# Attention values: probabilities packed for a head pair, with the values placed by DMA

**Profiler page.** The page is one execution under the profiler, slowest core; times in us unless marked ns, Lnnn a source line. Parts: engine busy times, 40 slices in busy tenths (PEclk is TensorE's granted clock), DMA queues, the critical chain, the costliest instruction groups (busy, mean ns, idle before and its releaser), DMA issues. The chain is left out here.

```text
span 1042.5 us, 21230 instructions
## 1 busy us (share of the span) xinstructions
PE 931.5 (89%) x6722; PEld 856.3 (82%) x6723; DVE 805.6 (77%) x1840; ACT 521.1 (50%) x1191; POOL 494.9 (47%) x604
## 2 busy tenths in 40 slices
PE   6699999999999999997799999988878778888873
PEld 5699999999999999987688888876777776877873
DVE  7899999999999999886698888983656562656562
ACT  6577677777777765543555444521333331333331
POOL 4346353545445454444245455541555453455554
PEclk9699999999999999999899999999999999999997
DMA  7213232222323211211534444467899954666650
GB/s 227 70 45 100 88 100 87 77 74 81 100 88 100 85 57 48 67 55 62 177 130 155 169 172 165 151 214 247 290 316 312 302 211 159 204 207 207 209 170 14
DMA packets 108328, 150.96 MB, mean 145 GB/s; under 512 B 21830, under 2 KB 72394, under 8 KB 108240
## 3 DMA queue, kind: packets, MB, share of 16 engines
q1 hardware_dynamic: 92880, 107.60, 33.8%
q0 software_dynamic: 15360, 42.24, 10.7%
HBM read 90.19 MB, written 65.90 MB: 150 GB/s over the span
## 5 line engine op out<-in xcount | busy, mean ns | idle before, releaser
L671 POOL TENSOR_TENSOR prob<-prob,row_sum 128x616 f32<-128x616 f32 x64 | 77.9, 1218 | 142.3 <-DVE row_sum L893 142.3
L75 PE MATMUL ps_h<-w_flat,eyT_hi 128*128 x320 | 98.9, 309 | 34.3 <-DVE eyT_lo L1648 33.8
L1529 POOL DMA_INDIRECT out<-prow x80 | 78.7, 984 | 84.4 <-DVE prow L1666 65.0
L1529 POOL DMA_INDIRECT rows_scratch<-prow x80 | 78.7, 984 | 83.1 <-DVE prow L1666 61.2
L1623 ACT ACTIVATE eyT_hi<-ps_ey 128x512 fp32r<-128x512 f32 x80 | 48.2, 603 | 130.4 <-PE ps_ey L1551 89.5
L1116 POOL DMA_INDIRECT rows_scratch<-row,slot x64 | 67.7, 1058 | 75.9 <-DVE row L1367 61.3
L1666 DVE TENSOR_TENSOR prow<-ps_z,prow 128x512 f32<-128x512 f32 x80 | 54.8, 685 | 58.5 <-PE ps_z L77 31.3
L75 PEld LDWEIGHTS ps_h<-w_flat,eyT_hi 128*128 128x128 f32 x320 | 62.4, 195 | 40.8 <-issue 40.5
L76 PE MATMUL ps_h<-w_flat,eyT_hi 128*128 x320 | 91.4, 286 | 0.0
L77 PE MATMUL ps_h<-w_flat,eyT_lo 128*128 x320 | 91.0, 284 | 0.0
L75 PE MATMUL ps_s<-M_hi,xT_hi 128*128 128x308 f32 x256 | 81.9, 320 | 7.4 <-PEq L387 4.1
(11 more groups left out here) (284 smaller groups left out, 3432.1 us busy)
## 6 DMA issues: line engine op xcount, KB each, us to landing
prow<-rows_scratch SPq DMA_DIRECT2D x160, 258.0 KB
rows_scratch<-blank SPq DMA_DIRECT2D x34, 258.0 KB, 2.9
xT_raw<-in_xT SPq DMA_DIRECT2D x32, 256.0 KB, 4.5
x_tok<-in_x SPq DMA_DIRECT2D x32, 256.0 KB, 2.8
x_scratch<-x_tok SPq DMA_DIRECT2D x32, 256.0 KB, 3.1
row<-x_scratch SPq DMA_DIRECT2D x16, 512.0 KB, 3.9
x_ahead<-in_x SPq DMA_DIRECT2D x26, 256.0 KB, 4.5
w_raw<-in_W SPq DMA_DIRECT2D x16, 256.0 KB
```

The source lines that it names most:

```text
L75: nc.tensor.matmul(out, lh, rh, start=start and n == 0, stop=False)
L671: nc.gpsimd.tensor_tensor(pr, pr, row_sum[i][:, :].unsqueeze(2).broadcast_to((P, H, CK)), ALU.mult).then_inc(normed, 1)
L1529: pool.indirect_dma_start(dram, bass.IndirectOffsetOnAxis(target, 0), row[u][:, i, 0:columns], None, bounds_check=bound, oob_is_err=False) ...
```

**Timings so far.**

| | before |
|---|---|
| median of 3 runs | 1049.77 us (1049.2 to 1050.84) |
| the profiled execution's own time | 1044.22 us, span 1042.5 us |
| mean granted TensorE clock | 0.971 |
| busy, share of the span | PE 89%, DVE 77%, ACT 50%, POOL 47% |
| first 490 us, busy: PE, DVE, ACT, POOL | 468.24, 444.07, 322.17, 230.64 us |
| the rest (552.5 us), the same | 463.26, 361.50, 198.95, 264.31 us |

**Reference program.**

```python
q = (layernorm(x) @ Wq).reshape(b, n, HEADS, DIM_HEAD)
k = (context @ Wk).reshape(b, m, HEADS, DIM_HEAD)
v = (context @ Wv).reshape(b, m, HEADS, DIM_HEAD)
sim = jnp.einsum('bihd,bjhd->bhij', q, k) * SCALE
attn = jax.nn.softmax(sim, axis=-1)
out = jnp.einsum('bhij,bjhd->bihd', attn, v).reshape(b, n, HEADS * DIM_HEAD)
x = x + jnp.tanh(g_xattn[0]) * (out @ Wout + bout)
x = x + jnp.tanh(g_ffn[0]) * ffn(layernorm(x))   # 16 experts, 2 chosen, and a shared one
```

**Change tried.** The keys of two heads are packed on the partitions of one product. The first 64 keys of both heads fill 128 partitions (main). The last 13 keys of both heads stand in slots of 16 rows, three times over in 96 partitions (tail): values high with probabilities high, values low with probabilities high, values high with probabilities low. So a pair of heads takes 3 main products and 1 tail product, 16 a batch for 24. GpSimd's scaling writes that order: one instruction for the main part and three for the tail. ScalarE reads the values out of PSUM twice (high, and raw), GpSimd makes their low part, and 8 DMAs on SyncE's queue put both parts in place. make_V moves to just after the value products of the batch before.

```diff
 MPAR = DC * GB * HK
-KP = 96
+KM = 64
+KX = 16
+KT = CK - KM
+KR = 3 * 2 * KX
...
         sb, ps, sem = allocator(nc, ctx)
-        ctxb, xT, x_tok, M, PT, V = a.ctxb, a.xT, a.x_tok, a.M, a.PT, a.V
+        ctxb, xT, x_tok, M, V_main, V_tail = a.ctxb, a.xT, a.x_tok, a.M, a.V_main, a.V_tail
+        PT_main = [sb(f"PT_main_{s}", [P, 4, N], F32R) for s in ("hi", "lo")]
+        PT_tail = sb("PT_tail", [KR, 4, N], F32R)
+        V_both, V_raw = sb("V_both", [CK, 2, H, DH], F32R), sb("V_raw", [CK, H, DH])
         x1_tok = [sb(f"x1_tok{i}", [P, 2, D]) for i in range(2)]
         prob = [sb(f"prob{i}", [P, HK]) for i in range(2)]
+        in_main = [sb(f"prob_main{i}", [P, 4, 2 * KM]) for i in range(2)]
+        in_tail = [sb(f"prob_tail{i}", [P, 4, KR]) for i in range(2)]
         row_max = [sb(f"row_max{i}", [P, H]) for i in range(2)]
...
                     sp.dma_start(dram[SLOT_ROWS:ROWS, :], c.blank[:, :]).then_inc(c.blanked, 16)
+
+                def place_V(b):
+
+                    sp.wait_ge(V_lo, b + 1)
+                    wait(sp, OT_done, 2 * b)
+                    for j in range(2):
+                        sp.dma_start(f32(V_main[half(j), :, :, half(j)]), f32(V_both[0:KM, :, j::2, :])).then_inc(V_in, 16)
+                        for r, part in enumerate((0, 1, 0)):
+                            at = (2 * r + j) * KX
+                            sp.dma_start(f32(V_tail[at:at + KT, :, half(j)]), f32(V_both[KM:CK, part, j::2, :])
+                                         ).then_inc(V_in, 16)
...
                             load_x_side(sp, c, a, b + 2, par)
+                        place_V(b)
                         if not (last and q == GB - 1):
...
                     pool.wait_ge(inv_done, 2 * b + i + 1)
-                    pr = prob[i][:, :].rearrange("p (h k) -> p h k", h=H)
-                    nc.gpsimd.tensor_tensor(pr, pr, row_sum[i][:, :].unsqueeze(2).broadcast_to((P, H, CK)),
+                    wait(pool, PT_done, 4 * b + 2 * i - 2)
+                    pr = prob[i][:, :].rearrange("p (q a k) -> p q a k", q=4, a=2)
+                    scale = row_sum[i][:, :].rearrange("p (q a) -> p q a", a=2).unsqueeze(3)
+                    nc.gpsimd.tensor_tensor(in_main[i][:, :, :].rearrange("p q (a k) -> p q a k", a=2),
+                                            pr[:, :, :, 0:KM], scale.broadcast_to((P, 4, 2, KM)),
                                             ALU.mult).then_inc(normed, 1)
+                    tail = in_tail[i][:, :, :].rearrange("p q (r a k) -> p q r a k", r=3, a=2)
+                    for r in range(3):
+                        nc.gpsimd.tensor_tensor(tail[:, :, r, :, 0:KT], pr[:, :, :, KM:],
+                                                scale.broadcast_to((P, 4, 2, KT)), ALU.mult).then_inc(tails_normed, 1)
...
                                                 ALU.add).then_inc(biased, 1)
+                        pool.wait_ge(V_read, 2 * b + 2)
+                        nc.gpsimd.tensor_tensor(V_both[:, 1, :, :], V_raw[:, :, :], f32(V_both[:, 0, :, :]),
+                                                ALU.subtract).then_inc(V_lo, 1)
                         norm(b, 1)
...
                     pe.wait_ge(PT_lo, 4 * b + 4)
-                    pe.wait_ge(V_lo, b + 1)
+                    pe.wait_ge(V_in, 128 * (b + 1))
                     wait(pe, x1_done, 2 * b)
...
                         for pr in range(2):
-                            pair = 2 * k + pr
-                            last = products(nc, ps_o[k][:, pr * N:(pr + 1) * N], [
-                                (V[0][:, pair, 2 * j:2 * j + 2, :].rearrange("p a e -> p (a e)"),
-                                 V[1][:, pair, 2 * j:2 * j + 2, :].rearrange("p a e -> p (a e)"),
-                                 PT[0][:, 2 * pair + j, :], PT[1][:, 2 * pair + j, :]) for j in range(2)])
+                            pair, out = 2 * k + pr, ps_o[k][:, pr * N:(pr + 1) * N]
+                            products(nc, out, [(V_main[:, 0, pair, :], V_main[:, 1, pair, :],
+                                                PT_main[0][:, pair, :], PT_main[1][:, pair, :])], stop=False)
+                            last = nc.tensor.matmul(out, V_tail[:, pair, :], PT_tail[:, pair, :],
+                                                    start=False, stop=True)
                         last.then_inc(OT_done, 1)
...
                         wait(pe, PT_lo, 4 * b + 2 * i + j - 1)
-                        for h in range(4):
-                            lo = (4 * j + h) * CK
-                            last = nc.tensor.transpose(ps_pt[j][0:CK, h * P:(h + 1) * P], prob[i][:, lo:lo + CK],
+                        if j == 1:
+                            pe.wait_ge(tails_normed, 3 * (2 * b + i + 1))
+                        rows, probs = (P, in_main[i]) if j == 0 else (KR, in_tail[i])
+                        for pair in range(4):
+                            last = nc.tensor.transpose(ps_pt[j][0:rows, pair * P:(pair + 1) * P], probs[:, pair, :],
                                                        c.ident[:, :])
...
                         if not last:
-                            wait(pe, V_lo, 0 if first and q == 0 else b)
                             make_M_units(b, q, 0)
...
                             attend_values(b - 1)
+                        make_V(b, q % 2, 2 * H * GROUPS if last else 2 * H + 4 * b + 1)
                         scores(b, g, q, 1)
                         if not last:
+                            pe.wait_ge(V_read, 2 * b + 2)
                             make_M_units(b, q, 1)
...
                             make_K(nc, pe, c, a, b + GB + 1, (q + 1) % GB)
-                        make_V(b, q % 2, 2 * H * GROUPS if last else 2 * H + 4 * b + 3)
                         transpose_probs(b, 1)
...
-            def V_out(s):
-                return V[s][0:CK, :, 0:4:3, :]
-
-            V_bank = ps_proj[0][0:CK, :].rearrange("p (a b e) -> p a b e", a=4, b=2)
-
-            def PT_out(s, i, j):
-                return PT[s][0:CK, 4 * j:4 * j + 4, i * P:(i + 1) * P]
-
-            def PT_bank(j):
-                return ps_pt[j][0:CK, :].rearrange("p (h n) -> p h n", h=4)
+            V_bank = ps_proj[0][0:CK, :].rearrange("p (h e) -> p h e", h=H)
+
+            def PT_bank(j, rows):
+                return ps_pt[j][rows, :].rearrange("p (a n) -> p a n", a=4)
...
                 def high_PT(b, i):
-                    for j in range(2):
-                        act.wait_ge(PT_done, 4 * b + 2 * i + j + 1)
-                        high(nc, PT_out(0, i, j), PT_bank(j), PT_hi)
+                    token = slice(i * P, (i + 1) * P)
+                    act.wait_ge(PT_done, 4 * b + 2 * i + 1)
+                    high(nc, PT_main[0][:, :, token], PT_bank(0, slice(0, P)), PT_hi)
+                    act.wait_ge(PT_done, 4 * b + 2 * i + 2)
+                    high(nc, PT_tail[:, :, token], PT_bank(1, slice(0, KR)), PT_hi)
+
+                def read_V(b):
+                    act.wait_ge(V_done, b + 1)
+                    wait(act, V_in, 128 * b)
+                    high(nc, V_both[:, 0, :, :], V_bank, V_read)
+                    nc.scalar.activation(V_raw[:, :, :], V_bank, ACT.Copy).then_inc(V_read, 1)
...
                             high_OT(b - 1)
+                        read_V(b)
                         if exists(g + 2):
...
                     v.wait_ge(max_done, 2 * b + i + 1)
-                    wait(v, PT_done, 4 * b + 2 * i - 2)
+                    wait(v, normed, 2 * b + i - 1)
+                    wait(v, tails_normed, 3 * (2 * b + i - 1))
                     nc.vector.tensor_tensor(prob[i][:, :].rearrange("p (a h k) -> p a h k", a=2, h=4), S,
...
                     v.wait_ge(exp_done, 2 * b + i + 1)
-                    wait(v, normed, 2 * b + i - 1)
                     nc.vector.tensor_reduce(row_sum[i][:, :], prob[i][:, :].rearrange("p (h k) -> p h k", h=H),
...
                 def low_PT(b, i):
-                    for j in range(2):
-                        v.wait_ge(PT_hi, 4 * b + 2 * i + j + 1)
-                        low(nc, PT_out(1, i, j), PT_out(0, i, j), PT_bank(j), PT_lo)
+                    token, third = slice(i * P, (i + 1) * P), slice(4 * KX, KR)
+                    v.wait_ge(PT_hi, 4 * b + 2 * i + 1)
+                    low(nc, PT_main[1][:, :, token], PT_main[0][:, :, token], PT_bank(0, slice(0, P)), PT_lo)
+                    v.wait_ge(PT_hi, 4 * b + 2 * i + 2)
+                    low(nc, PT_tail[third, :, token], PT_tail[third, :, token], PT_bank(1, third), PT_lo)
```

More of the change, by code:

```diff
@@ L176, in attention_tensors @@
     a.M = [sb(f"M_{s}", [P, 2 * MPAR], F32R) for s in ("hi", "lo")]
-    a.PT = [sb(f"PT_{s}", [KP, H, N], F32R) for s in ("hi", "lo")]
-    a.V = [sb(f"V_{s}", [KP, 4, 4, DH], F32R) for s in ("hi", "lo")]
+    a.V_main = sb("V_main", [P, 2, 4, 2 * DH], F32R)
+    a.V_tail = sb("V_tail", [KR, 4, 2 * DH], F32R)
     a.ps_proj = [ps(f"ps_proj{i}", [P, 512]) for i in range(2)]
@@ L431, in _ @@
```

(13 more changed lines are left out.)

**Predicted.** TensorE was taken as the attention limit, at 14.1 us per batch; 1.0 us less was worth 32 us, but GpSimd scaling and late values give 14.1 to 14.4, 3 to 13 us more overall: 1055 us, range 1031 to 1082.

**Effect.** Change in run time: +6.3%.

The kernel with the change takes 1115.18 us (median of 10 runs, 1111.21 to 1122.59) against 1049.54 us before on the same chips: a ratio of 1.0633, with a 95% interval of 1.0601 to 1.0664. It is slower by 66 us, outside the range given. The profiled execution took 1116.62 us, its span is 1114.9 us.

A forecast was written before the change was run, and what follows sets the result against it.

The forecast's parts named there:

- the same chain: Values path: GpSimd scaling, bias and subtraction end at 8.3 us, then eight DMAs; values land at 14.5 to 15.3 us.
- The start of the copies: Values path on GpSimd: scaling, bias and subtraction end 8.3 us after the value products, then eight DMAs are issued.
- The longer scaling: GpSimd's scaling: 1.22 us in one instruction becomes one of 512 and three of 104 elements, an estimated 2.1 us.
- the issue of the copies: Values path: eight DMAs issued at 0.55 us each, from two taking 1.11 us.
- What was left behind the issues: End of the values path: the last DMA lands 2 to 3 us after its issue.
- A stall ahead of the value products lets the next scaling start earlier, so half the gap stays: Attention batches: about half the gap between 14.5 to 15.3 and 13.6 us stays, giving 14.1 to 14.4 us per batch.
- The last batch of a group: Last batch of six groups: GpSimd also splits a context ahead of the values; 3 us allowed in all.
- VectorE does not stand in the way: Attention stage: VectorE, 47.2 of 50 us busy, loses the subtraction for the values and is no hindrance.
- the best case: Small DMAs overlap, landing within about 5 us of the subtraction; only the 0.5 us wait stays: 1034 us.
- The 0.5 us wait of the second tail transposes for GpSimd's scaling: Second half of a batch: scaling tails end about 10.8 us after value products, wanted at 10.3: 13.6 us per batch.

**Why the prediction was wrong.**

The main cause: the values reach the value products too late. The values go through GpSimd's low part and then eight copies that SyncE issues one after another, 16.2 us after the value products before them, where the rest of a batch needs about 14.3. The kernel took 1115.18 us, against 1049.54 before. With the eight copies and the wait for them left out (the products then read zeros) it took 1055.58 us; with all copies kept and the low part of the values made 3 us earlier, by VectorE, 1061.17 us. The forecast was 1055 us, between 3 and 13 us slower: the same chain was foreseen but priced too low, and the clock and a loop through VectorE were not in it.

- **The start of the copies was right.** The forecast had GpSimd's low part done 8.3 us after the value products; it was 8.2 us. The longer scaling was taken as 2.1 us and took 2.07 (1.05 + 1.02).
- **The term that was mis-sized: the issue of the copies.** Eight at 0.55 us, as for the small loads of the kernel before, would be 4.4 us. A tail copy of 13 KB took about 0.85 us to issue (2.56 us for three) and a large one 0.66 us: 6.7 us. What was left behind the issues was less than foreseen, 1.3 us to the products. So a batch that starts without a wait for values ahead of it took 16.2 us, not 14.5 to 15.3. With the six tail copies left out, 78 of the 334 KB, the kernel took 1058.36 us, so it is the time of their issue and not the bytes. The Trainium skill says in "DMA: Bandwidth & Descriptors", section "Issuing engines are not separate DMA queues", that the sequencer's time to start a DMA is usually small beside the DMA itself. Here the measurement decides otherwise: a tail copy took a median of 0.83 us to issue, and about 2.1 us passed from the start of the last copy's issue to the products that waited for it.
- **"A stall ahead of the value products lets the next scaling start earlier, so half the gap stays" failed where the clock fell.** The scaling did start earlier: 1.8 us after the value products in one batch that had waited, 3.7 us in one that had not. In the two places ahead of the last group where the clock stayed up, half the gap did stay: 16.17 us and then 14.28 or 14.26. But after 12 of 15 waits TensorE ran at half clock for some 3 us. The copies were then out earlier (13.9 to 14.4 us after the value products, for 14.9), but TensorE's own work was late, VectorE's last low part of the probabilities ended at 15.4 to 15.6 us instead of 14.0, and the batch took 15.5 to 15.7 us. The clock was not in the forecast at all; it cost some 16 us by these batches' times, 20 us of TensorE's time.
- **The last batch of a group was priced too low.** 3 us were allowed for all six. GpSimd's two context instructions (0.84 and 0.85 us) delay the values there, and the batch took 17.8 to 18.8 us, against about 16.2 in others without such a wait ahead: about 2 us each, some 12 us in all.
- **"VectorE does not stand in the way" failed, and with it the best case.** The forecast had 1034 us if the values came in time and VectorE was no hindrance. With no copies at all the kernel took 1055.58 us (1047.59 before, beside it), and 1054.76 us with the extra tail scaling gone too, at 14.27 us a batch. VectorE's 9.0 us from the second scores to the last probabilities, then 5.3 us of TensorE (value products, making of the values, second scores), form a loop. The change took 8 products (1.0 us) out of that loop and put the making of the values (1.2 us) in. With the values made in the old place again, and GpSimd's then unread low part left out, the kernel took 1033.78 us (1042.09 before, beside it), 13.7 us a batch, and VectorE paused for 0.17 us in the batch read. That this is close to the 1034 us is chance: that kernel leaves out copies, low part and two tail scalings.
- **The 0.5 us wait of the second tail transposes for GpSimd's scaling was there** (at most 0.4 us in the records), though the forecast's sum does not give it: 8.5 + 2.1 us is 10.6, not 10.8, and the 10.3 us it was set against has no row. In the batch read the scaling started at 8.9 us and ended at 10.9. Measured alone, it was worth little: with one tail scaling for three the kernel took 1110.31 us, and the wait moved to the value products.

What stays open: some 7 us of the 65.6 us that the attention stage lost have no name, and no kernel that keeps the copies and also makes the values in the old place was tried.

**What to carry to other kernels.**

When an operand gets a longer way (another engine's queue, then several DMAs), add up the way from its first input to its first reader against the time of one step, and price each DMA's issue by the form that will be issued, one by one, since they leave the queue in a row. When TensorE is busy 100% and a second engine 94%, work taken from TensorE pays only down to the next limit: here from 14.1 us a batch to VectorE's 13.7, and work moved into a loop between the two (14.27 us) took it back. Waits of 2 to 3 us on TensorE are to be priced with the half clock behind them: here 12 of 15 brought it, at about 1.3 us each.

**What the runs showed of the hardware that was not expected.**

Copies within SBUF of 13 rows, 13 KB, took longer to issue on SyncE's queue than ones of 64 rows, 128 KB: 0.81 to 1.57 us, median 0.83, against 0.66 to 0.70 us, median 0.67. TensorE's granted clock went to 0.50 some 0.6 us after the end of a wait of 3 us, with the engine already at work again, and 3 waits of the 15 of 2 us or more, of 2.2, 2.3 and 2.9 us, passed without it.
